# First attention of a fused decoder: eight buffers of probabilities instead of six, and the values' products nine slots behind the scores instead of seven

## What was changed

The two rings get eight buffers each. Six are as before; the two additional ones lie in buffers that the next stages use (`kvw`, `kvT`, `rel`), and are read and written through `probs_of` and `turned_probs`. The values' products come nine slots behind the scores. What hangs on them moves by one or two slots: the prefix's products of a window from slot 8 to slot 9, the normalisation from 11 to 13, the transpose of y from 12 to 14, its high part from 13 to 15, its low part from 14 to 16. The loop over slots is four slots longer. The projections, the loads and the output projection stay in their slots.

```diff
-        SLOTS = START + UNITS + 3 * G
-        EXP, LOW, TURN, ATTEND = 1, 2, 3, 7
+        SLOTS = START + UNITS + 4 * G
+        EXP, LOW, TURN, ATTEND = 1, 2, 3, 9
...
-        RING = 6
+        RING, OWN = 8, 6
         nmax = sb("nmax", [P, RING], F32)
-        probs, probsT = sb("probs", [P, RING, 2 * T], F16), sb("probsT", [P, RING, 2 * T], F16)
+        probs, probsT = sb("probs", [P, OWN, 2 * T], F16), sb("probsT", [P, OWN, 2 * T], F16)
+        more = m.kvw[:, :, :].rearrange("p k n -> p (k n)").bitcast(F16).rearrange("p (u n) -> p u n", u=RING - OWN)
+        more_T = [a[:, :].bitcast(F16) for a in (m.kvT, m.rel)]
...
+        def probs_of(u, count=1):
+
+            i = u % RING
+            return probs[:, i:i + count, :] if i < OWN else more[:, i - OWN:i - OWN + count, :]
+
+        def turned_probs(u):
+            i = u % RING
+            return probsT[:, i, :] if i < OWN else more_T[i - OWN]
...
# TensorE, in the loop over slots
-                    if j == 0 and (w := window(s, 2)) is not None:
+                    if j == 1 and (w := window(s, 2)) is not None:
                         prefix_attend(w)
...
-                    if j == 0 and (w := window(s, 3)) is not None:
+                    if j == 2 and (w := window(s, 3)) is not None:
                         turn_y(w)
...
# ScalarE
-                    if j == 1 and (w := window(s, 3)) is not None:
+                    if j == 3 and (w := window(s, 3)) is not None:
                         act.wait_ge(yt_ready, w + 1)
...
# VectorE
-                    if j == 3 and (w := window(s, 2)) is not None:
+                    if j == 1 and (w := window(s, 3)) is not None:
                         normalise(w)
...
-                    if j == 2 and (w := window(s, 3)) is not None:
+                    if j == 0 and (w := window(s, 4)) is not None:
                         dve.wait_ge(yt_hi, w + 1)
```

More of the change, by code:

```diff
@@ L247, in turn_probs @@
                     wait(sp, av_done, u - RING + 1)
-                    sp.dma_start(probsT[:, u % RING, 0:2 * n].rearrange("p (c q) -> p c q", q=P), probs[:, u % RING, 0:2 * n], transpose=True)\
+                    sp.dma_start(turned_probs(u)[:, 0:2 * n].rearrange("p (c q) -> p c q", q=P), probs_of(u)[:, 0, 0:2 * n], transpose=True)\
                         .then_inc(turned[u % RING], 16)
@@ L385, in attend @@
                     for c in range(last):
-                        hi, lo = (probsT[:, u % RING, n * P:(n + 1) * P] for n in (c, last + c))
+                        hi, lo = (turned_probs(u)[:, n * P:(n + 1) * P] for n in (c, last + c))
                         mm = three(OB[w % 2][:, j * HS:(j + 1) * HS], hi, lo,
@@ L545, in _ @@
                         shift = nmax[:, u % RING:u % RING + 1]
-                        act.activation(probs[:, u % RING, 0:n], SC[u % 4][:, 0:n], ACT.Exp, bias=shift).then_inc(exp_hi, 1)
+                        act.activation(probs_of(u)[:, 0, 0:n], SC[u % 4][:, 0:n], ACT.Exp, bias=shift).then_inc(exp_hi, 1)
                         act.activation(SC[u % 4][:, 0:n], SC[u % 4][:, 0:n], ACT.Exp, bias=shift).then_inc(exp_done, 1)
@@ L590, in probs_lo @@
                 def probs_lo(u):
-                    n, at = key_len(u), slice(u % RING, u % RING + 2)
+                    n, both_heads = key_len(u), probs_of(u, 2)
                     dve.wait_ge(exp_done, u + 2)
-                    split_lo(dve, probs[:, at, n:2 * n], pair(u)[:, :, 0:n], 1.0, probs[:, at, 0:n]).then_inc(exp_lo, 1)
+                    split_lo(dve, both_heads[:, :, n:2 * n], pair(u)[:, :, 0:n], 1.0, both_heads[:, :, 0:n]).then_inc(exp_lo, 1)
                 def normalise(w):
```

## What the kernel has to compute

```python
qkv = jnp.einsum('btc,oc->bto', x, w_attn)           # w_attn: 3072 x 1024
q, k, v = jnp.split(qkv, 3, axis=-1)                 # 32 heads of 32
q, k = _apply_rope(q, cos, sin), _apply_rope(k, cos, sin)
scores = jnp.einsum('bhqd,bhkd->bhqk', q, k) / jnp.sqrt(hd)
scores = jnp.where(causal, scores, -jnp.inf)         # T = 512
y = jnp.einsum('bhqk,bhkd->bhqd', jax.nn.softmax(scores, axis=-1), v)
ascores = jnp.einsum('bhqd,xhkd->bhqk', q, ak) / jnp.sqrt(C)   # ak, av: 10 rows of adapter_wte
y = y + jnp.einsum('bhqk,xhkd->bhqd', gating[0] * softmax(ascores), av)
return jnp.einsum('btc,oc->bto', y, w_proj)
```

## Baseline

| | before |
|---|---|
| time, median of 3 runs | 581.29 us (578.8 to 582.4) |
| profiled execution: its own time, and the span of its slowest core | 581.36 us, 579.3 us |
| spans of the eight cores | 564.6 to 579.3 us |
| TensorE busy | 507.1 us (88%) |
| VectorE busy | 423.7 us (73%) |
| ScalarE busy | 325.5 us (56%) |
| GpSimd busy | 253.5 us (44%) |
| first and last products with the probabilities | 49.6 and 291.1 us |

### One profiled run, no edit

The page is one execution under the profiler, slowest core; times in us unless marked ns, Lnnn a source line. Parts: engine busy times, 40 slices in busy tenths (PEclk is TensorE's granted clock), DMA queues, the critical chain, the costliest instruction groups (busy, mean ns, idle before and its releaser), DMA issues. The chain is left out here.

```text
span 579.3 us, 12962 instructions; the slowest of 8 cores (564.6 to 579.3 us)
## 1 busy us (share of the span) xinstructions
PE 507.1 (88%) x4942; PEld 313.5 (54%) x4942; DVE 423.7 (73%) x833; ACT 325.5 (56%) x685; POOL 253.5 (44%) x326
## 2 busy tenths in 40 slices
PE   3878899999999999987989899999897799899982
PEld 1444556565656556553434355555795467695430
DVE  3668878787878777768646877788579587576485
ACT  3558777776878686767415213322368687466120
POOL 2376858697887774320000022033256374315120
PEclk9999999999999999988999899999999989999998
DMA  8766979999999978976814073030039910758600
GB/s 213 250 191 121 230 162 195 152 168 183 174 190 163 179 114 140 208 146 148 171 44 172 0 299 139 1 145 1 1 95 294 355 59 2 291 219 164 128 0 37
DMA packets 101406, 86.08 MB, mean 149 GB/s; under 512 B 90208, under 2 KB 91744, under 8 KB 100064
## 3 DMA queue, kind: packets, MB, share of 16 engines
q1 hardware_dynamic: 98688, 72.28, 53.3%
q0 software_dynamic: 2464, 12.85, 8.6%
q10 hardware_dynamic: 192, 0.13, 0.1%
HBM read 66.10 MB, written 0.52 MB: 115 GB/s over the span
## 5 line engine op out<-in xcount | busy, mean ns | idle before, releaser
L325 PE MATMUL bank<-wb_h,xT 128*128 128x384 f16 x512 | 147.1, 332 | 13.7 <-DVE wb_l L76 9.3
L546 ACT ACTIVATE a_probs<-bank,a_nmax 128x128 f16<-128x128 f32 (+3 forms) x128 | 68.6, 536 | 40.1 <-DVE a_nmax L588 26.2
L325 PE MATMUL bank<-wb_l,xT 128*128 128x384 f16 x256 | 84.8, 331 | 0.0
L588 DVE TENSOR_REDUCE a_nmax<-bank 128x2 f32<-128x256 f32 (+3 forms) x64 | 52.5, 820 | 38.2 <-PE bank L374 37.9
L325 PEld LDWEIGHTS bank<-wb_h,xT 128*128 128x128 f16 x512 | 50.3, 98 | 43.9 <-DVE wb_l L76 11.4
L547 ACT ACTIVATE bank<-bank,a_nmax 128x128 f32<-128x128 f32 (+3 forms) x128 | 65.3, 510 | 0.0
L76 DVE SCALAR_TENSOR_TENSOR a_probs<-bank,a_probs 128x256 f16<-128x256 f32 (+3 forms) x64 | 52.2, 815 | 0.0
L754 POOL TENSOR_TENSOR a_t<-a_qk,a_cos 128x256 f32<-128x256 f32 x32 | 25.8, 805 | 58.9 <-ACT a_qk L501 42.4
L843 POOL TENSOR_TENSOR de_rstd<-de_ve,de_half 128x1 f32<-128x1 f32 x12 | 6.6, 550 | 87.2 <-DVE de_ve L824 87.2
L300 PE MATMUL bank<-a_v_h,a_probsT 128*128 128x33 f16 x320 | 37.8, 179 | 6.4 <-DMA a_probsT<-a_probs 3.8
L736 POOL TENSOR_TENSOR wb_l<-x,wb_h 128x768 f16<-128x768 f32 x24 | 39.7, 1652 | 2.0
(11 more groups left out here) (318 smaller groups left out, 1432.1 us busy)
## 6 DMA issues: line engine op xcount, KB each, us to landing
x<-in_w_attn POOLq DMA_DIRECT2D x24, 384.0 KB, 5.6
s<-in_w_q SPq DMA_DIRECT2D x1, 4096.0 KB, 14.3
s<-in_w_xq SPq DMA_DIRECT2D x2, 2048.0 KB, 13.2
l_s<-in_w_o SPq DMA_DIRECT2D x1, 4096.0 KB, 19.1
s<-in_w_xk SPq DMA_DIRECT2D x1, 4096.0 KB, 21.9
l_s<-in_ctxT SPq DMA_DIRECT2D x1, 4096.0 KB, 13.4
x<-in_w_attn SPq DMA_DIRECT2D x8, 384.0 KB, 9.0
s<-in_ctx_rows SPq DMA_DIRECT2D x1, 3072.0 KB, 11.4
```

The lines of the kernel that those rows point to most:

```text
L325: mm = pe.matmul(LIN[i % 2][:, 0:QKV], m.xT[:, i, k, int(p == 2), :], (w_l if p == 1 else w_h)[:, lg % 2, k, :], start=(n == 0), stop=(n = ...
L546: act.activation(probs[:, u % RING, 0:n], SC[u % 4][:, 0:n], ACT.Exp, bias=shift).then_inc(exp_hi, 1)
L588: dve.tensor_reduce(nmax[:, u % RING:u % RING + 2], pair(u)[:, :, 0:key_len(u)], AX.X, ALU.max, negate=True).then_inc(peaked, 1)
```

## On the chip

Slower: a run takes 0.8% more time than it did.

The changed kernel is slower: 587.70 us against 582.26 us (medians of 19 runs each), a ratio of 1.008 with a 95% interval of 1.0056 to 1.0105.

What follows compares the result with a forecast made beforehand. TensorE was taken to bound the first attention, so only its waits could change. Savings of 8.5 us, less 5 for y's low part and 0.5 at the end, gave -3 us: 578.3 us, range 571.5 to 584.

Steps and rivals of the forecast that it cites:

- TensorE sets the pace and only waits can come or go: First attention: TensorE busy 28.70 of a typical 30 us; the change leaves its work alone and only removes or adds waits.
- two waits go: TensorE, first attention: waits for turned probabilities (3.8 us) and the prefix's low part (3.7 us) can be removed.
- the scores wait 1 us less for the low probabilities: TensorE's scores: about 1 us of their 3.9 us wait goes, as ScalarE and VectorE get less held up.
- the whole 8.5 us of savings: TensorE, first attention: the three wait reductions together, 8.5 us at most, entered whole in the sum.
- a new wait for y's low part appears: Window's first slot: products wait for VectorE, up to 0.5 us; taken as 0.17 us over some 28 windows, about 5 us.
- y's chain two slots later costs 0.5 us at the end: Last window: y's chain comes two slots later, mostly under output projections, adding 0.5 us.
- The sum: Whole kernel: -8.5 + 5 + 0.5 = -3 us, forecast 578.3 us.
- The way to the other side: The new wait takes its full 0.5 us in all 28 windows: 14 us against 8.5 saved, kernel about 587 us.

## Review

### Why the prediction was wrong

The main cause, shown: with the change TensorE waits about 14.5 us for the low part of y and not 2.3 (means of the eight cores), because VectorE has that operation behind the low part of v, which itself waits for ScalarE behind two exponentials. (Each of these numbers is kept as two fp16 halves; the low part is the remainder, and v's belongs to the projection that has just been finished.) With y's low part moved ahead of v's on VectorE, and all else of the change kept, the wait was 2.0 us and the first attention 6.3 us shorter than in the changed kernel, whose loss had been 5.6; the kernel took 0.9908 of the time of the one before on one chip and 0.9973 on another, there with a wait of 2.7 us and 1 inside the interval. With ScalarE's copies of the projection moved ahead of its exponentials instead, the wait was 3.1 us and the kernel 0.9884 of the one before (four runs). The change itself was 1.008 of it, and 1.0038 on the chip of the last two figures.

- **That TensorE sets the pace and only waits can come or go: right.** Its busy time stayed (507.1 and 507.5 us). All its waits up to 305 us grew by 6.8 us in mean, the first attention by 303.4 - 297.8 = 5.6 us, and what comes after it took as long as before (274.5 and 274.7 us).
- **That two waits go, 3.8 us for transposed probabilities and 3.7 us for the low part of the prefix's probabilities: right.** The first shrank to 0.2 us on the slowest core, the second went. Two more buffers without the larger distance left the first at 5.7 us in mean.
- **That the scores wait 1 us less for the low probabilities: wrong, but small.** They waited 4.8 us in mean and not 4.1. The sum also took the whole 8.5 us of savings, which it had called the most that there can be, as its middle value.
- **That a new wait for y's low part appears, since VectorE now has v's low part ahead of it: right in kind, and the step that failed in size.** I took 0.17 us in each of 28 windows (a window is four heads' worth of one tile of 128 queries), 5 us. It grew by 14.5 - 2.3 = 12.2 us. It isn't spread: two windows in four have none, and the other two 1.13 and 0.96 us each.
- **Why it was taken too small.** I read one window of the kernel before, one of 512 keys, got 0.5 us from it, and then cut it to a third on the assumption that ScalarE would catch up once it no longer waited for transposes. It did not: it still ran its exponentials ahead of the copy of v, and VectorE still sat idle for 0.74 and 0.92 us in the two windows, where it had been 0.33 and 0.43. And I left TensorE where it was in time. In the window that I read, it had waited 0.5 us for the prefix's low part earlier in the same slot, and the change takes that wait away: TensorE then comes 0.5 us earlier to a product that has not become ready earlier. In this window most of one saving was turned into the new wait in the very slot in which it was made. The window of 384 keys had no such wait. There my sum would have given 0.25 us (v's low part ends at 183.88, plus 0.28, against 183.91); the rest of its 0.96 us comes from both sides: TensorE reaches the end of the slot's projection 0.4 us earlier, because the prefix's products have moved to the next slot and the values' products in this one are now those of a smaller tile, and it no longer has the transpose of y behind it (0.1 us); and VectorE starts v's low part 0.4 us later, of which 0.16 us are ScalarE's copy of y's high part, which the change puts right ahead of those exponentials. All this is read from the traces and was not tried by itself.
- **That y's chain two slots later costs 0.5 us at the end: of the right order.** From the last transposes of the prefix's probabilities to the next stage it took 35.9 us instead of 35.0, 0.9 us more (means of eight cores). How much of that is y's chain was not separated.
- **The sum.** -7.2 for the two waits gone (3.6 each in mean), +12.2 for y's low part, +0.7 for the scores leaves 5.7 us; the first attention grew by 5.6. That is closer than the account is, for all waits together grew by 6.8 us. The way to the other side that I had named, a new wait of 14 us and 587 us in all, is close to what was measured, in part by luck: it was 0.5 us in each of 28 windows, and what came was about 1 us in half of them. I had put it at the edge and a gain of 3 us in the middle, with a range that ended at 584 us.

What stays open: with the order on VectorE mended, a steady round (sixteen units, four windows) was still 30.66 us against 29.89 before. The waits say that the low probabilities are then what comes late, behind the same idle time on VectorE; with ScalarE's order mended it was 30.10. The two together were not tried.

### What to carry to other kernels

When an operation is moved to another slot, look at what stands ahead of it in its engine's program order there, and at what that one waits for: the wait of the operation ahead is inherited whole, here 0.74 us for a move that put nothing but one operation of 0.29 us in front. Work that frees a bank or a buffer for the engine that sets the pace belongs ahead of work that nobody needs soon. A saving on the leading engine counts only up to the next thing that it then reaches too early, so a wait removed and a wait added in the same slot must be read together and not as two terms. And one window stands for the others only if it has the same work: here the four windows of a round have 128 to 512 keys, and the new wait was 0, 0, 0.96 and 1.13 us.

### What the runs showed that I had not expected

- Two more buffers were worth nothing at seven slots (ratio 1.0012), and at nine, with y's low part first, about 1% by the ratios (0.9908 with eight buffers, 1.0007 with six) and 2.8 us by the profiles: the depth of a ring and the distance between producer and consumer are best set together.
- What they brought at nine slots came in the first round (30.9 us against 33.3, one profile each), and not from the steady state: with six and with eight buffers a steady round was 30.66 us. In another profile of the kernel with eight, two of the eight cores had a first round of 36 us, so this is the less certain of the two.
- In each of the kernels with the products nine slots behind, the length of a steady round repeats within 0.05 us on all but a few cores, while the whole time scatters by 1% and more. Where a change acts on a loop that repeats, the period of the loop settles in one profile what the ratio leaves open after many runs.
- Moving two copies ahead of two exponentials on ScalarE, which at 56% busy looks far from a limit, made the kernel 1.5% faster than the changed one on the same chip (four and ten runs).
